# Loading the last x tiles after the affine step instead of after the row sums, ahead of each store

### What is the reference?

```python
scores = x.mean(axis=1) @ router_w + router_b          # x: 16 x 512 x 512, 4 experts
top1 = jnp.argmax(scores, axis=-1)
support = jnp.einsum('bnh,bhk->bnk', x, expert_w[top1])
out = jnp.einsum('bnm,bmk->bnk', adj, support)
# mean and variance of out over all batches of one expert
y = (out - m) * inv * bn_gamma[top1][:, None, :] + bn_beta[top1][:, None, :]
x = _layernorm(x + relu(y), axis=-1)
```

### What was edited?

Before, the load of batch j + 6 (j from 2 to 9) stood behind the store of batch j - 2 and waited until `rows(j)` had ended. Now it stands ahead of that store and waits for GpSimd's `affine(j)`. The eight load semaphores, shared in a ring, become sixteen, one for each batch; with them VectorE's loop over batches 2 to 13 becomes straight code, of the same instructions on data, in the same order. Loads 0 to 7, the stores after the eighth load, and the work of the other engines stand as before.

```diff
-        loaded_row = [sem(f"loaded_row{q}") for q in range(RING)]
+        loaded_row = [sem(f"loaded_row{j}") for j in range(B)]
 ...
             for j in range(2):
 
                 sp.wait_ge(aff_v, sum(AFF_DVE[:j + 1]))
                 sp.wait_ge(aff_a, C * (j + 1) - sum(AFF_DVE[:j + 1]))
-                load_rows(j + AHEAD, j + AHEAD)
+                load_rows(j + AHEAD)
             for j in range(2, B - AHEAD):
+
+                sp.wait_ge(aff_p, C * (j - 1))
+                load_rows(j + AHEAD)
                 store_rows(j - 2)
-
-                sp.wait_ge(summed, C * (j + 1))
-                load_rows(j + AHEAD, ring(j + AHEAD))
             for j in range(B - AHEAD - 2, B - BY_CHUNK):
                 store_rows(j)
 ...
-            def rows(j, q, l, rounds, before=True):
-
-                dve.wait_ge(loaded_row[l], rounds * 16 + 16)
+            def rows(j, before=True):
+
+                q = j % 2
+                dve.wait_ge(loaded_row[j], 16)
                 for c in range(C):
                     if before and c == RECIP_AT:
-                        deviations(j - 1, 1 - q)
+                        deviations(j - 1)
                     dve.wait_ge(turned, C * j + c + 1)
                     nc.vector.scalar_tensor_tensor(slot(X0 + j, c), bank[C * q + c][:, :], 0.0, slot(X0 + j, c), ALU.max,
                                                    ALU.add, accum_out=s1[q][:, c:c + 1]).then_inc(summed, 1)
 ...
-            rows(0, 0, 0, 0, before=False)
-            rows(1, 1, 1, 0)
-            final(0, 0)
-
-            with dve.Fori(0, (B - 4) // AHEAD) as r:
-                for u in range(AHEAD):
-                    j, q = r * AHEAD + 2 + u, u % 2
-                    rows(j, q, 2 + u, r)
-                    final(j - 1, 1 - q)
-            rows(B - 2, 0, 0, 1)
-            final(B - 3, 1)
-            rows(B - 1, 1, 1, 1)
-            final(B - 2, 0)
+            rows(0, before=False)
+            for j in range(1, B):
+                rows(j)
+                final(j - 1)
```

More of the change, by code:

```diff
@@ L32, in build @@
     AHEAD = 6
-    RING = AHEAD + 2
     X0, OUT0, T0 = 0, 6, 6 + B
@@ L162, in build @@
         BY_CHUNK = 3
-        def ring(j):
-            return j % (B - 2) if j % (B - 2) < 2 else 2 + (j - 2) % AHEAD
         block = ctx.enter_context(nc.Block())
@@ L202, in _, with load_rows @@
                 load_xa(i)
-            def load_rows(j, q):
+            def load_rows(j):
                 sp.dma_start(slot(X0 + j).rearrange("p (c h) -> p c h", c=C),
-                             x_rows[bass.ds(j, 1)].rearrange("b p c h -> (b p) c h")).then_inc(loaded_row[q], 16)
+                             x_rows[bass.ds(j, 1)].rearrange("b p c h -> (b p) c h")).then_inc(loaded_row[j], 16)
             def store_rows(j):
@@ L217, in _ @@
             sp.wait_ge(loaded_w_last, 16)
-            load_rows(0, 0)
-            load_rows(1, 1)
+            load_rows(0)
+            load_rows(1)
             sp.wait_ge(o_full, C * (B - 1))
-            load_rows(4, 4)
-            load_rows(5, 5)
+            load_rows(4)
+            load_rows(5)
             sp.wait_ge(o_full, C * B)
-            load_rows(2, 2)
-            load_rows(3, 3)
+            load_rows(2)
+            load_rows(3)
             for j in range(2):
@@ L700, in rows, with deviations, final @@
                                                    ALU.add, accum_out=s1[q][:, c:c + 1]).then_inc(summed, 1)
-            def deviations(j, q):
+            def deviations(j):
+                q = j % 2
                 dve.wait_ge(sd_done, j + 1)
-                if not (isinstance(j, int) and j < 2):
+                if j >= 2:
                     dve.wait_ge(fin_a, FIN_ACT * (j - 1))
                 nc.vector.reciprocal(rs[q][:, :], sd[q][:, :]).then_inc(rs_done, 1)
-            def final(j, q):
+            def final(j):
+                q = j % 2
                 dve.wait_ge(nm_done, j + 1)
```

### What did one profiled run look like?

The page is one execution under the profiler, slowest core; times in us unless marked ns, Lnnn a source line. Parts: engine busy times, 40 slices in busy tenths (PEclk is TensorE's granted clock), DMA queues, the critical chain, the costliest instruction groups (busy, mean ns, idle before and its releaser), DMA issues.

```text
span 451.3 us, 7016 instructions
## 1 busy us (share of the span) xinstructions
PE 402.1 (89%) x1890; PEld 334.5 (74%) x1890; DVE 359.1 (80%) x821; ACT 241.5 (54%) x488; POOL 139.2 (31%) x166
## 2 busy tenths in 40 slices
PE   7879999999999999999999999999999995575620
PEld 6658888888888888888888888888888885464520
DVE  4887977786968787878778787878784689999992
ACT  4534363645454545454545454545452527999992
POOL 3453404040404040404040403031200008999940
PEclk9989999999999999999999999999999999969785
DMA  7743625343433435252525252525202778899998
GB/s 225 241 163 124 273 97 184 105 175 116 163 137 142 155 123 179 100 186 93 186 93 186 93 186 93 186 93 186 93 6 93 282 259 292 283 389 408 408 407 339
DMA packets 28315, 85.07 MB, mean 189 GB/s; under 512 B 2064, under 2 KB 2064, under 8 KB 24592
## 3 DMA queue, kind: packets, MB, share of 16 engines
q1 hardware_dynamic: 23952, 68.18, 42.0%
q0 software_dynamic: 4352, 16.78, 10.7%
HBM read 68.18 MB, written 16.78 MB: 188 GB/s over the span
## 4 chain that ended last, share of the span: by engine, by line
PE 77%; DVE 10%; issue 4%; POOL 3%; DMA 2%; ACT 1%; DVEq 1%; POOLq 0%; SPq 0%
PE bank L743 25%; PE bank L745 25%; PE bank L744 25%; DVE arena L699 4%; POOL arena L317 3%; DVE arena L712 2%; DVE xlo L497 1%; PE bank L853 1%; DMA arena<-x_dram 1%; DVE alo L497 1%; DMA arena<-adj_t_dram 1%; PE bank L750 0%; DVE arena L642 0%; ACT router_w_rows L468 0%; DVEq L699 0%
## 5 line engine op out<-in xcount | busy, mean ns | idle before, releaser
L743 PE MATMUL bank<-ahi,xhi 128*128 128x512 f32 x256 | 102.4, 400 | 5.5 <-DVE alo L497 3.3
L745 PE MATMUL bank<-ahi,xlo 128*128 128x512 f32 x256 | 100.6, 393 | 0.0
L744 PE MATMUL bank<-alo,xhi 128*128 128x512 f32 x256 | 100.3, 392 | 0.0
L743 PE MATMUL bank<-thi,whi 128*128 128x512 f32 x240 | 93.4, 389 | 0.0
L745 PE MATMUL bank<-thi,wlo 128*128 128x512 f32 x240 | 93.4, 389 | 0.0
L744 PE MATMUL bank<-tlo,whi 128*128 128x512 f32 x240 | 93.4, 389 | 0.0
L267 POOL DMA_DIRECT2D arena<-w_dram x16 | 12.4, 776 | 245.1 <-issue 245.1
L384 ACT ACTIVATE thi<-bank 128x512 fp32r<-128x512 f32 x64 | 38.0, 597 | 76.0 <-PE bank L745 75.4
L374 ACT ACTIVATE whi<-arena 128x512 fp32r<-128x512 f32 x60 | 32.9, 620 | 68.6 <-DMA arena<-w_dram 68.6
L529 DVE TENSOR_TENSOR tlo<-bank,thi 128x512 fp32r<-128x512 f32 x64 | 43.8, 687 | 32.0 <-ACT thi L384 32.0
L497 DVE TENSOR_TENSOR xlo<-arena,xhi 128x512 fp32r<-128x512 f32 x64 | 43.8, 740 | 24.3 <-ACT xhi L352 19.3
(11 more groups left out here) (90 smaller groups left out, 539.3 us busy)
## 6 DMA issues: line engine op xcount, KB each, us to landing
arena<-x_dram SPq DMA_DIRECT2D x30, 1024.0 KB, 5.5
arena<-w_dram POOLq DMA_DIRECT2D x16, 1024.0 KB, 5.8
arena<-adj_t_dram SPq DMA_DIRECT2D x14, 1024.0 KB, 4.8
out_dram<-arena SPq DMA_DIRECT2D x13, 1024.0 KB, 11.1
out_dram<-arena SPq DMA_DIRECT2D x12, 256.0 KB, 4.9
arena<-x_dram SPq DMA_DIRECT2D x8, 256.0 KB, 5.5
arena<-adj_t_dram SPq DMA_DIRECT2D x8, 256.0 KB, 5.7
router_w_rows<-router_wt_dram SPq DMA_DIRECT2D x1, 1024.0 KB, 7.2
```

What stands on the lines that cost most here:

```text
L743: nc.tensor.matmul(dst, shi, mhi, start=start, stop=False)
L744: nc.tensor.matmul(dst, shi, mlo, start=False, stop=False)
L745: return nc.tensor.matmul(dst, slo, mhi, start=False, stop=stop)
```

### How long did it take before?

| what | value |
|---|---|
| median of 3 runs | 453.48 us (453.33 to 453.81) |
| the profiled execution | 453.12 us, span 451.3 us |
| busy: PE, DVE, ACT, POOL | 402.1, 359.1, 241.5, 139.2 us |
| moved by DMA | 85.07 MB, mean 189 GB/s |
| DMA share, 400 to 440 us | 1.05 |
| last work of any compute engine ends | 443.93 us |

### What did the forecast say?

It took the last stage's transfers as the bound. Filling the hole was worth 3.3 us, 3.0 by bytes; it took 3.2 us off 453.48, giving 450.3 us, between 449.0 and 451.7, with 0.91 for faster by over 0.2%.

### What happened to the run time?

New time over old: 0.9944, so faster.

The changed kernel takes 450.58 us (median of 5 runs, 450.50 to 451.09), the kernel before 453.44 us beside it (452.94 to 453.81). The ratio is 0.9944 (0.9933 to 0.9955), 2.9 us less. The profiled execution took 450.58 us, with a span of 448.7 us, 2.6 us less than the 451.3 us of before. (That profiled execution of the kernel before took 453.12 us, 0.3 us under its median; so the span gives 2.6 us where the medians give 2.9.) The first stage takes no part in it: VectorE's first affine instruction of the last stage starts at 372.15 us before and at 372.11 us after.

What follows compares the result with a forecast made beforehand.

Steps and rivals of the forecast that it cites:

- Transfers set the end of the kernel before: Last stage: DMA engines full from 386 us to nearly the end; span ends at 451.3 us, 7.4 us behind VectorE.
- Load 8 goes 5.5 us sooner and is queued while earlier loads run: Last stage: load 8 issued at 379.79 us instead of 385.34, filling the hole; later loads some 4 to 5 us sooner.
- The hole is what the end gains, 3.3 us: DMA engines at 382 to 386 us, share 0.18: filling it gains 3.3 us, or 3.0 us by bytes.
- The hoped-for lift from 373 to 408 GB/s in a deeper queue: Last stage's DMA transfers: a deeper queue may raise their rate, giving part of a microsecond more.
- The floor of compute: End of last stage: last store can't land before about 447.4 us, so the gain is at most 3.9 us.
- Straight code counted as nothing: VectorE, last stage: removed register work shows only if the compute floor binds; nothing counted for it.
- The rival of the forecast: VectorE, last stage: straight code fetched through full DMA engines stalls it some 8 us, about 455 us; slower given 0.03.

### Why was the prediction right, and which term was too large?

**The main cause.** The last stage is bound by its transfers, which ran dry for a few microseconds near its start, and the change fills most of that hole. It lets one load of 1.05 MB go 5.5 us sooner, ahead of the first store, into DMA engines that would have stood still, and 1.05 MB is 2.6 us at the 408 GB/s of full engines, which is what the span lost. The mean busy share of the DMA engines at 382 to 386 us went from 0.18 to 0.70, and the time from 453.44 to 450.58 us. With the move of the loads alone, VectorE's loop kept, the ratio was 0.9942 (0.9925 to 0.9958), against 0.9944 (0.9933 to 0.9955) for the whole change. With the straight code and the new semaphores alone it was 1.0004 (0.9994 to 1.0013).

**Transfers set the end of the kernel before: right.** The forecast read this from 7.4 us between VectorE's end and the end of the span, with the DMA engines full. With 2 MB of loads taken out of the kernel before the time fell by a ratio of 0.9913 and the span ended 3.0 us after VectorE. So about 3.0 of the 7.4 us are the floor, and 4.4 us were backlog.

**Load 8 goes 5.5 us sooner and is queued while earlier loads run: right.** It was issued at 379.81 us, where 379.79 was forecast. Load 9 went right behind store 0, at 385.26 us, and the later loads 4.9 to 5.7 us sooner than before, where 4 to 5 us were forecast. Both parts of the edit are needed. The affine wait with the load left behind the store gave 453.25 us, ratio 1.0000 (0.9990 to 1.0009), with the hole at 0.23. The load ahead of the store, but still waiting for the row sums, gave 454.72 us, ratio 1.0038 (1.0025 to 1.0050). There the hole stays, and the refill behind it starts slowly: at 386 to 387 us the share was 0.38 with a load and a store queued, against 1.01 in the kernel with the straight code alone, where the store goes first. The cause of the slow start is open. The second store also stands behind a load's wait there. The Trainium skill, page "DMA: Bandwidth & Descriptors", section "Anatomy of one DMA — SWDGE (gpsimd) path", states that DMA engines don't wait on semaphores: the wait is done on the issuing sequencer before dispatch. The trace agrees, on SyncE's queue: in the kernel with the load in front store 1 went at 389.88 us, 0.46 us behind the load that waited, while it went at 388.54 us in the one with the straight code alone, where the store is in front. The engines still had the first load and the first store to move then, so this delay is not shown to have cost time.

**The hole is what the end gains, 3.3 us: right in kind, too large.** The forecast took the hole as filled for good ("the engines never run dry afterwards"). But load 8 is only 1 MB, and nothing followed it until store 0 at 384.82 us. The share was 0.50 at 384 to 385 us and 0.31 in the next microsecond. So the filled part of those 4 us is 4 us x (0.70 - 0.18) = 2.1 us, and 4 us x 0.30 = 1.2 us of the hole remain. This is the mis-sized term: 3.3 us, or 3.0 us by bytes, of which the forecast took 3.2 us, where the span lost 2.6 us. What was at hand for it is the size of the one transfer that could go early. The forecast's bytes were 4 us x (373 - 70) GB/s = 1.2 MB, and load 8 is 1.05 MB, 2.6 us at 408 GB/s; the next item of the queue, store 0, could not go sooner than at 384.69 us, and its data follow about a microsecond behind its issue.

The measured gain, 2.6 us of span, is that load whole: from 366 to 440 us the changed kernel moved 1.04 MB more (361 against 347 GB/s over 74 us). It is more than the 2.1 us of the hole alone, as the engines were also a little fuller on both sides of it, 365 GB/s against 332 at 378 to 382 us and 402 against 351 at 394 to 398 us. The medians differ by 2.9 us, with an interval of 2.0 to 3.0 us; the 0.3 us between the two is that the profiled execution of the kernel before was that much under its median. So the 450.3 us of the forecast come closer to the measured 450.58 us than its term for the hole deserves, and this is in part luck.

**The hoped-for lift from 373 to 408 GB/s in a deeper queue: not seen at 390 to 394 us**, where the changed kernel moved 347 GB/s. At 394 to 398 us it moved 402, against 351 before. It is in the 1.04 MB above, and no gain can be booked for it apart from them.

**The floor of compute: the mechanism was right, its numbers not.** It was put at 443.93 + 3.5 = 447.4 us. The wait behind VectorE's end is 3.0 us, not 3.5, as both kernels with 2 MB less show (3.0 and 3.1 us). VectorE's end was later, 444.73 us, so the floor was 447.7 us, and the changed kernel ended 1.0 us above it. Taking 2 MB more from the changed kernel, 5.1 us of transfers, brought about 1.4 us by the ratios (0.9913, 0.9878 to 0.9947, against 0.9944), which overlap, and 0.9 us by the wait behind VectorE. Backlog and compute now end almost together.

**Straight code counted as nothing: right for the time, but not for VectorE.** It was expected to remove register work. From the first affine instruction to its last, VectorE took 71.8 to 72.0 us in the three kernels with the loop and 72.3 to 73.0 us in the five with straight code, one profile of each. The difference lies in the 45 instructions that normalise (`final`): 26.3 us in the kernel before, 27.1 us in the changed one, and every other group of the stage the same within 0.1 us. The rival of the forecast, a stall of some 8 us while straight code is fetched, did not come: VectorE stood idle for 0.5 us in the stage, before and after, and the profile counts 12 packets of instructions in the changed kernel and 11 in the one before. Its 8 us rested on no row. Its 455 us is also the end of a span (443.93 + 8 + 3.5 us); the time would be some 2 us more. The 0.8 us by which VectorE was later in the changed kernel cost nothing that the runs resolve: with the loop kept, the ratio was the same. It eats part of the room for the next step.

### What carries over to other kernels?

Where transfers set the end, look for the moment at which their queue runs dry, however early in the stage: one load of 1.05 MB moved into a hole there took 2.6 us off the end of the span, over 60 us later. A load that waits on an in-order queue needs two things, a wait that is over early and no later wait in front of it; either one alone gave nothing or, for a reason that stays open, cost 0.4%. When you size the gain, count the bytes that can be issued until the next item of the queue is free to go, not the length of the hole, and put beside it the floor that the compute engine's end sets.

### What did the runs show of the hardware?

Straight code did not make VectorE faster than a hardware loop with the same instructions on data; it was 0.4 to 1.3 us slower over 72 us, one profile of each kernel. The two arrangements fall into other rhythms: three `final` instructions take 1.45 us in some batches and up to 2.74 us in others. The timeline of the kernel after, the three chunks of batches 7 to 10:

```profile
411.20 1.45 DVE L710 TENSOR_SCALAR arena<-arena,row_stats 128x512 f32<-128x512 f32 x3
...
415.08 2.16 DVE L710 TENSOR_SCALAR arena<-arena,row_stats 128x512 f32<-128x512 f32 x3
...
419.65 1.45 DVE L710 TENSOR_SCALAR arena<-arena,row_stats 128x512 f32<-128x512 f32 x3
...
423.53 2.16 DVE L710 TENSOR_SCALAR arena<-arena,row_stats 128x512 f32<-128x512 f32 x3
```

In the two groups of 2.16 us GpSimd's affine instructions ran beside VectorE for 1.7 us, in the two of 1.45 us for 0.4 us. The last two such groups of the kernel, when GpSimd has no affine work left, take 1.45 us. The Trainium skill, page "GPSIMD Engine Reference", section "1. Specifications", states that GpSimd's SBUF interfaces are shared with VectorE and contend with VectorE instructions that run in a 2-port mode or have two SBUF inputs. The trace goes with it, but it does not show the mode of an instruction, and no run took GpSimd's work away, so the cause of the slower batches stays open.
